# A language-model layer on eight cores: Gram matrices a unit later, single weight loads, earlier scores, paired vector steps, and a tail that turns its activations

## The chip, the cores and the metric

The kernel runs on all 8 cores of one Trainium2 chip. Every core runs the same program on its own inputs; no data passes between cores while it runs. The metric is the device time in microseconds (us) of the slowest core. A core has five engines with queues of their own: TensorE (PE in the profile, its weight loads PEld), VectorE (DVE), ScalarE (ACT), GpSimd (POOL) and SyncE (SP, which here only issues transfers). They wait for each other through semaphores.

## What is computed

One layer over 16 sequences of 128 tokens, 256 channels. Tokens are looked up in an adaptive table (a head of 2500 rows with 256 columns, tails with 64 or 16) and projected; then attention with 16 heads of 16 channels is added, and a quantized feed-forward part.

```python
h = _L0_tok_ref(x, ...)                       # gathered rows times head_w or a tail's matrix
h = h + _L0_attn_ref(_layernorm(h), Wq, bq, Wk, bk, Wv, bv)
h = h + _L0_ffn_ref(_layernorm(h), w1, conv_w, conv_b, w2)
# attention: the landmarks are the 128 tokens themselves, so the three kernels are one softmax S
V = K.T / max(sum(K, axis=-2))                # the maximum is over ALL sequences and heads
for _ in range(6):
    KV = K @ V
    V = 0.25 * V @ (13 I - KV @ (15 I - KV @ (7 I - KV)))
X = (kernel_1 @ V) @ (kernel_3 @ Value)
# feed-forward: act_quant, 256->1024 with ternary w1, depthwise conv of 3 taps, silu, act_quant, 1024->256
act_quant(x) = clip(round(x * s), -128, 127) / s,  s = 127 / max|x| over a token's channels
```

## The kernel before, in words

Each core gives out two sequences (`OWN`), but the maximum c of the column sums is over all 16, so every core computes all 16 softmaxes. A core takes the sequences in pairs and each sequence in two units of 8 heads, 32 units in all.

The **front** of a pair has steps of these kinds. T: four turned 128x128 blocks of gathered embeddings (`run_front`, line 551), copied by ScalarE (`embT_round`, L846) and, from the third pair on, split into an upper and a lower part by VectorE (L1068). H: the products with the projection (L567 in plain f32 for the first two pairs, L570 in three or two terms after them), then layer-norm statistics on VectorE (L1028, L1037, L1040), a power on GpSimd (`power`, L489) and the norm on VectorE (L1049). X: the turned norm (L580, ScalarE L858 or L860). Q and K: products (L590 plain, L593 in terms), copied with their bias by VectorE (L1076, L1082). V for the own pair only (L602).

A **unit** then has scores S (`scores`, L623), the row maximum on VectorE (L1099), eight exponentials on ScalarE (`exps`, L872), a reciprocal on VectorE (L1114) and column sums C on TensorE (`colsum`, L634). Scores of unit n+1 wait for the exponentials of unit n-1. Up to unit 3 the order of TensorE is the table `FIRST_STEPS`; VectorE's, ScalarE's and GpSimd's orders there are written out by hand (`POWER_AFTER` says behind which gather each power stands). From unit 3 on front steps are placed by how many units they come ahead (`FRONT`).

GpSimd issues the gathers of embeddings, a head row and a tail row for each sequence (`gather_heads` L469, `gather_tails` L475); the tail rows are masked into place by `place` (L417). SyncE loads the token ids, the projection, and behind the third sequence's tail gather Wq, Wk, Wv and the biases, which all count on one semaphore `wb_loaded` (L438 to L443).

For the two own sequences the softmaxes are kept in `S`. From unit `FIRST_GRAM` on, each unit has one `transpose_s` (four heads turned, L650, into `one2`), a copy on VectorE (`st_copy`, L1127) and one `gram` of the group before (L661: S turned times S, and S times the values, into `gy_banks`, two banks), copied by VectorE (`gy_copy`, L1121). There are eight such groups of four heads.

After the last unit come the **steps to c**: the maximum over one partition (L1210), a turn (L700), the maximum of that, its reciprocal, a product that spreads it (L703) and a copy (L1216), with fill products of `keep_clock` (L533, fp32 ones times ones, two passes each) between. VectorE then makes E from each Gram matrix (`e0`, L1223).

The **iteration** runs five rounds for each own sequence: E times E (`q_step`, L715), a copy on ScalarE (L912), a vector step (`w_step`, L1255), a product (`p_step`, L721) and a copy on ScalarE (L916), each for four groups of four heads. The sixth round is done on vectors: four steps, each with four groups g of `rows_step` (four products of 32 rows, L732, eight passes), `rows_copy` on ScalarE (L920), `cols_step` (one turn, L738) and `cols_copy` on VectorE (L1270, L1272, L1279). `last_step` interleaves them: the rows of group k, then the columns of group k-2. The feed-forward part of the first own sequence is spread over the second one's iteration; that of the second is the **tail**, which runs alone: norm and quantization (L1294 to L1324), `ff_inputs` (L753), `ff_hidden` (L762), dequantization (L1334), the convolution (half on TensorE with `taps`, L773; half on VectorE, L1341 and L1348), silu on ScalarE (L937, L967), the maximum over channels (`ff_pmax` L1357, turned at L779, L1362), its reciprocal (L1366) spread over the partitions (`ff_rows`, L784, copied at L942), scaling (L1372 on VectorE, L526 on GpSimd for the second half), clipping (L1377), rounding (L1381), `ff_out` (L790) and the sum (L1388).

## Time and profile before

| | us |
|---|---|
| median of 3 runs (lowest, highest) | 278.79 (277.91, 284.09) |
| the profiled execution's own time | 276.64 |
| its span on the slowest core, core 2 | 274.8 |
| spans of all cores | 267.2 to 274.8 |
| TensorE busy on core 2 | 256.0 (93%) |
| VectorE, ScalarE, GpSimd busy | 201.8, 170.1, 62.2 |

Times in the rows are microseconds from the start of a core's span. A row of a timeline gives start, duration, engine, line, operation, output and inputs, and in brackets how long the engine was idle before and what ended it.
### The profile page before, as it was taken

How to read it: one execution, taken by the hardware profiler on the slowest of the kernel's cores; microseconds unless marked ns; L12 is line 12 of the kernel's file. 1: busy time of each engine (PE TensorE's matmuls, PEld its weight loads, DVE VectorE, ACT ScalarE, POOL GpSimd, SP SyncE). 2: the span in 40 equal slices, each digit the busy share in tenths (PEclk: the TensorE clock that was granted, in tenths of full speed). 3: DMA queues.
4: the chain of work that ended last, by engine and by line, in shares of the span. 5: the costliest groups of instructions: out<-in, count | busy, mean ns of one | idle time of the engine just before them, and what ended most of it. 6: DMA issues, size and time to landing. Idle time of an engine off the chain costs nothing.

```text
span 274.8 us, 6532 instructions; the slowest of 8 cores (267.2 to 274.8 us)
## 1 busy us (share of the span) xinstructions
PE 256.0 (93%) x2491; PEld 215.0 (78%) x2491; DVE 201.8 (73%) x463; ACT 170.1 (62%) x667; POOL 62.2 (23%) x80
## 2 busy tenths in 40 slices
PE   8748899799999999999999899999999999999893
PEld 8646787577777787777777699999669999966881
DVE  5540689687889787788888597989747898655585
ACT  3100428788897959979998656666546567653130
POOL 6782488787101010125300000000000000000002
PEclk9985899999999999999999999999999999999999
DMA  3050000000000000000000820000000000000000
GB/s 78 4 139 4 2 4 4 4 2 5 4 0 4 2 0 4 0 2 4 0 2 0 226 86 0 0 2 0 2 2 0 4 0 2 1 21 2 0 2 20
DMA packets 5120, 4.40 MB, mean 16 GB/s; under 512 B 1980, under 2 KB 4832, under 8 KB 5088
## 3 DMA queue, kind: packets, MB, share of 16 engines
q1 hardware_dynamic: 3808, 3.83, 5.0%
q0 software_dynamic: 1280, 0.15, 0.6%
q8 instruction: 20, 0.33, 0.5%
q14 instruction: 12, 0.10, 0.1%
HBM read 6.19 MB, written 0.26 MB: 23 GB/s over the span
## 4 chain that ended last, share of the span: by engine, by line
PE 72%; DVE 10%; ACT 9%; issue 5%; DMA 1%; another core or an unknown queue 0%; DVEq 0%
PE sc L721 13%; PE sc L715 12%; PE sc L623 9%; ACT e_buf L872 6%; PE one L634 5%; PE pair L570 4%; PE sc L732 4%; PE pair L661 3%; PE sc L738 3%; PE pair L593 3%; PE pair L567 3%; PE sc L533 3%; PE sc L567 1%; PE one L551 1%; DVE pmax L1357 1%
## 5 line engine op out<-in xcount | busy, mean ns | idle before, releaser
L872 ACT ACTIVATE e_buf<-sc,nmax 128x128 f32<-128x128 f32 x224 | 79.1, 409 | 5.4 <-DVE nmax L1099 5.3
L872 ACT ACTIVATION_READ_ACCUMULATOR e_buf<-sc,nmax 128x1 f32 x224 | 55.5, 249 | 0.0
L1099 DVE TENSOR_REDUCE nmax<-sc 128x8 f32<-128x1024 f32 x32 | 39.0, 1220 | 7.4 <-PE sc L623 6.4
L721 PE MATMUL sc<-space,e_buf 128*128 128x128 f32 x320 | 38.0, 276 | 0.2 <-DVE space L1255 0.2
L623 PE MATMUL sc<-qk_space 32*128 32x256 f32 x256 | 36.2, 399 | 1.9 <-ACT e_buf L872 1.6
L715 PE MATMUL sc<-E 128*128 128x128 f32 x320 | 37.4, 275 | 0.0
L721 PEld LDWEIGHTS sc<-space,e_buf 128*128 128x128 f32 x320 | 36.7, 192 | 0.4 <-DVE space L1255 0.4
L715 PEld LDWEIGHTS sc<-E 128*128 128x128 f32 x320 | 36.5, 192 | 0.0
L1255 DVE SCALAR_TENSOR_TENSOR space<-E,e_buf 128x512 f32<-128x512 f32 x40 | 27.1, 690 | 10.6 <-ACT e_buf L912 10.5
L912 ACT ACTIVATE e_buf<-sc 128x512 f32<-128x512 f32 x40 | 23.9, 597 | 15.2 <-PE sc L715 15.2
L916 ACT ACTIVATE E<-sc 128x512 f32<-128x512 f32 x40 | 23.9, 598 | 13.8 <-PE sc L721 13.7
L623 PEld LDWEIGHTS sc<-qk_space 32*128 32x128 f32 x256 | 22.5, 184 | 8.6 <-issue 6.1
L523 POOL TENSOR_TENSOR rstd<-rstd,half 128x1 f32<-128x1 f32 x2 | 1.2, 589 | 119.9 <-DVE rstd L1303 119.9
L469 POOL DMA_INDIRECT space<-in_head_emb,idx_head x16 | 17.8, 1110 | 7.0 <-POOL tails L424 3.2
L634 PE MATMUL one<-e_buf,rz 128*32 128x128 f32 x448 | 18.0, 279 | 1.1 <-DVE rz L1114 1.1
L634 PEld LDWEIGHTS one<-e_buf,rz 128*32 128x32 f32 x448 | 10.5, 109 | 10.1 <-issue 8.5
L570 PE MATMUL pair<-w_part,embT 128*128 128x256 f32 x132 | 18.5, 289 | 0.0
L475 POOL DMA_INDIRECT tails<-in_tail_emb,idx_tail x16 | 16.4, 1027 | 4.6 <-issue 4.6
L489 POOL TENSOR_TENSOR rstd<-rstd,half 128x2 f32<-128x2 f32 x8 | 5.7, 717 | 50.8 <-DVE rstd L1040 50.7
L570 PEld LDWEIGHTS pair<-w_part,embT 128*128 128x128 f32 x132 | 16.4, 188 | 0.2 <-issue 0.2
L533 PE MATMUL sc<-ones 128*128 128x128 f32 x106 | 14.5, 301 | 1.2 <-POOL ones L460 1.2
L533 PEld LDWEIGHTS sc<-ones 128*128 128x128 f32 x106 | 14.0, 216 | 1.2 <-POOL ones L460 1.2
(189 smaller groups left out, 420.7 us busy)
## 6 DMA issues: line engine op xcount, KB each, us to landing
qk_space<-in_w SPq DMA_DIRECT2D x2, 1024.0 KB, 9.1
E<-in_wcat SPq DMA_DIRECT2D x1, 512.0 KB
space<-in_head_emb,idx_head POOLq DMA_INDIRECT x16, 2.3
tails<-in_tail_emb,idx_tail POOLq DMA_INDIRECT x16, 2.4
E<-in_wq SPq DMA_DIRECT2D x1, 256.0 KB
E<-in_wk SPq DMA_DIRECT2D x1, 256.0 KB
E<-in_wv SPq DMA_DIRECT2D x1, 256.0 KB
out<-y_out SPq DMA_DIRECT2D x2, 128.0 KB, 2.1
```

The source lines that it names most:

```text
L469: nc.gpsimd.indirect_dma_start(out=emb[:, n, 0:HEAD_W], out_offset=None, in_=head_emb, in_offset=bass.IndirectOffsetOnAxis(ap=idx_head[:, ...
L533: pe.matmul(at[:, 0:128], ones[:, :], ones[:, :], start=True, stop=True)
L570: mm = pe.matmul(h_of(p, part), embT[p % 2][x][:, c, cols], w_parts[y][:, c, :], start=(c == 0 and x + y == 0), stop=(c == 3 and y == 1))
L623: mm = pe.matmul(sc[:, j, t * 2 * L:(t + 1) * 2 * L], qT[p % 3][r, t, i * L:(i + 1) * L], kT[p % 3][r, t, :, i * L:(i + 1) * L], start=Tru ...
L634: mm = pe.matmul(one1[CW * k:CW * (k + 1), o:o + L], row_window(at, h), e[:, h, :], start=(at == 0 and h < 4), stop=(at == NUNITS - 1), sk ...
L715: mm = pe.matmul(sc[:, g, i * L:(i + 1) * L], E[:, b, g, i, :], E[:, b, g, i, :], start=True, stop=True)
L721: mm = pe.matmul(sc[:, g, i * L:(i + 1) * L], Q[:, g, i, :], W[:, g, i, :], start=True, stop=True)
L872: ins = act_e.activation(e[:, h, :], sc[:, j, o:o + L], ACT.Exp, bias=nmax[:, at % 2, h:h + 1], accum_out=rsum[:, at % 2, h:h + 1])
L912: act_e.activation(Q[:, g, :, :], sc[:, g, :].rearrange("p (i l) -> p i l", i=GH), ACT.Copy).then_inc(q_copied, 1)
L916: act_e.activation(E[:, b, g, :, :], sc[:, g, :].rearrange("p (i l) -> p i l", i=GH), ACT.Copy, scale=0.25).then_inc(e_copied, 1)
L1099: dve.tensor_reduce(nmax[:, at % 2, :], sc[:, 2 * u:2 * u + 2, :].rearrange("p j (i l) -> p (j i) l", i=4), AX.X, ALU.max, negate=True).th ...
L1255: dve.scalar_tensor_tensor(out=W[:, g, :, :], in0=E[:, b, g, :, :], scalar=3.0, in1=Q[:, g, :, :], op0=ALU.mult, op1=ALU.add).then_inc(w_r ...
```

## The change

Seven edits are made together.

1. **Grams.** `FIRST_GRAM` goes from 23 to 24. The last `transpose_s` stands behind the last column sums, and the last `gram` in place of five fill products after the product that spreads c. It writes two banks of `sc`, and the third group of the first iteration waits for its copy. The copies of the last turn and of the last two Grams are made by ScalarE, two of them ahead of and one behind its load of the silu table.
2. **Loads.** SyncE issues Wk and its bias behind the fourth sequence's tail gather, Wq behind the fifth's and Wv behind the sixth's, each with a semaphore of its own.
3. **First steps.** The table and the orders of ScalarE and VectorE are written anew, so that K, Q and the scores of the first pair come before the third pair's H. Three powers move on GpSimd's queue.
4. **Vector steps.** All work of `last_step` is on pairs of groups: one semaphore count, one ScalarE copy and one VectorE instruction for two groups (the last step keeps two subtractions), and TensorE runs all rows of a step, then all turns.
5. **Quantization** of the norm: reciprocal times rstd times 127 is one 1-wide step, and one of the two 256-wide scalings goes.
6. **Tail, convolution.** The middle tap of the VectorE half is made by ScalarE, and VectorE's first tap waits for it tile by tile.
7. **Tail, second quantization.** Each half of the activations is turned on TensorE (`ff_turn`), and VectorE takes the maximum over 512 from PSUM. The reciprocal's row stays in PSUM; VectorE scales both halves with it, GpSimd's part goes. Fill products: 24 become 16, 11 become 3, 4 stay and 6 are added.

```diff
-FIRST_GRAM = 23
+FIRST_GRAM = 24
...
-FIRST_STEPS = [("T", 0, 0), ("H", 0, 0), ("T", 1, 0), ("H", 1, 0), ("T", 0, 1), ("H", 0, 1), ("T", 1, 1), ("H", 1, 1), ("T", 0, 2),
...
+FIRST_STEPS = [("T", 0, 0), ("H", 0, 0), ("T", 1, 0), ("H", 1, 0), ("T", 0, 1), ("H", 0, 1), ("T", 1, 1), ("X", 0, 0), ("H", 1, 1),
...
-POWER_AFTER = {("tails", 4): 0, ("heads", 6): 1, ("heads", 9): 2, ("tails", 12): 3}
+POWER_AFTER = {("heads", 4): 0, ("heads", 6): 1, ("tails", 9): 2, ("tails", 12): 3}
...
-            sp.wait_ge(tails_loaded[2], 16)
-            for at, src in ((WQ_AT, wq), (WK_AT, wk), (WV_AT, wv)):
-                sp.dma_start(w_whole[:, at:at + KC, :], src.rearrange("(c p) n -> p c n", p=128)).then_inc(wb_loaded, 16)
...
+            sp.wait_ge(tails_loaded[3], 16)
+            sp.dma_start(w_whole[:, WK_AT:WV_AT, :], wk.rearrange("(c p) n -> p c n", p=128)).then_inc(wk_loaded, 16)
+            sp.dma_start(bk_sb[:, :], bk).then_inc(wk_loaded, 16)
+            sp.wait_ge(tails_loaded[4], 16)
+            sp.dma_start(w_whole[:, WQ_AT:WK_AT, :], wq.rearrange("(c p) n -> p c n", p=128)).then_inc(wq_loaded, 16)
...
-                if 0 <= k < NOWN:
+                if 0 <= k < NOWN - 1:
                     transpose_s(k)
             colsum(NUNITS - 1)
+            transpose_s(NOWN - 1)
...
             pe.matmul(one1[:, 128:129], minus[:, :], cone[0:1, 1:2], start=True, stop=True).then_inc(cb_ready, 1)
-            keep_clock(5)
+            gram(NOWN - 1)
...
+                    elif g == 2:
+                        pe.wait_ge(gy_copied, NOWN)
...
-                order = [(s, g) for s in range(LAST) for g in range(NG)]
-                lag = 2
-                for k in range(len(order) + lag):
-                    if k < len(order):
-                        rows_step(b, *order[k])
-                    if k >= lag:
-                        cols_step(b, *order[k - lag])
+                for s in range(LAST):
+                    for j in range(PAIRS):
+                        rows_step(b, s, j)
+                    for j in range(PAIRS):
+                        cols_step(b, s, j)
...
+            def ff_turn(f, half):
+
+                pe.wait_ge(dequant_ready, 2 * f + half + 1)
+                pe.wait_ge(silu_ready, 2 * f + half + 1)
+                for c in range(4):
+                    mm = pe.transpose(pair1[:, half, c * L:(c + 1) * L], act[:, 4 * half + c, :], ident[:, :])
+                mm.then_inc(silu_turned, 1)
...
-            keep_clock(24)
+            keep_clock(16)
             ff_inputs(f)
             ff_hidden(f)
             ff_conv(f)
-            keep_clock(11, one1)
-            ff_max(f)
+            keep_clock(3, one1)
+            ff_turn(f, 0)
             keep_clock(4, one1)
+            ff_turn(f, 1)
+            keep_clock(6, one1)
             ff_rows(f)
...
+            gy_copy(NOWN - 2)
+            st_copy(NOWN - 1)
             act_e.activation(warm[:, :], ones[:, 0:1], ACT.Silu)
+            gy_copy(NOWN - 1)
...
-                step(dve.tensor_scalar(xh2[:, :], xh2[:, :], rs, ainv[:, 0:1], ALU.mult, ALU.mult))
+                step(dve.tensor_scalar(afac[:, :], ainv[:, 0:1], rs, 127.0, ALU.mult, ALU.mult))
+                done()
+                step(dve.tensor_scalar(xh2[:, :], xh2[:, :], afac[:, 0:1], 127.0, ALU.mult, ALU.min))
...
-            ff_conv0(f, 1)
-            ff_conv(f, 0, 1)
+            for c in range(HC // 2, HC):
+                dve.wait_ge(conv_begun, c - HC // 2 + 1)
+                ins = dve.scalar_tensor_tensor(out=act[:, c, :], in0=hid[:, c, 0:L], scalar=cw_sb[:, c, 0:1], in1=act[:, c, :],
+                                               op0=ALU.mult, op1=ALU.add)
+            step(ins)
             ff_conv(f, 2, 1)
-            ff_pmax(f, 0)
-            ff_pmax(f, 1)
-            ff_scale2(f)
-            ff_scaled(f, 0)
+            for part in range(2):
+                dve.wait_ge(silu_turned, part + 1)
+                step(dve.tensor_reduce(amaxes[:, part:part + 1], pair1[:, part, :], AX.X, ALU.max, apply_absolute_value=True))
```

How it moves instructions is seen at three places. TensorE in the ramp, from the second half of the second pair's embeddings on; `space` is gathered embeddings (T), `E,G` the plain H, `xhat` X, `G,E` Q or K, `w_part,embT` H in terms, `qk_space` scores. Before:

```order
L551 MATMUL sc<-ident,space 128x128 x4
L567 MATMUL pair<-E,G 128x256 x4
L551 MATMUL one<-ident,space 128x128 x4
L580 MATMUL pair<-ident,xhat 128x128 x4
L590 MATMUL one<-G,E 128x256 x4
L551 MATMUL sc<-ident,space 128x128 x4
L590 MATMUL sc<-G,E 128x256 x4
L570 MATMUL pair<-w_part,embT 128x256 x22
L580 MATMUL one<-ident,xhat 128x128 x4
L623 MATMUL sc<-qk_space 128x256 x4
L590 MATMUL pair<-G,E 128x256 x4
L623 MATMUL sc<-qk_space 128x256 x4
```

Now:

```order
L556 MATMUL sc<-ident,space 128x128 x4
L585 MATMUL one<-ident,xhat 128x128 x4
L572 MATMUL pair<-E,G 128x256 x4
L595 MATMUL pair<-G,E 128x256 x4
L556 MATMUL one<-ident,space 128x128 x4
L595 MATMUL sc<-G,E 128x256 x4
L585 MATMUL sc<-ident,xhat 128x128 x4
L556 MATMUL one<-ident,space 128x128 x4
L628 MATMUL sc<-qk_space 128x256 x4
L575 MATMUL pair<-w_part,embT 128x256 x11
L628 MATMUL sc<-qk_space 128x256 x4
L595 MATMUL pair<-G,E 128x256 x4
```

The X of the first pair stands ahead of the second pair's last H; K and Q follow, and the first scores come before any H in terms.

TensorE in the vector steps of an own sequence; `sc<-E,Y` and `sc<-E,vec` are rows, `sc<-ident,rows` the turns. Before:

```order
L721 MATMUL sc<-space,e_buf 128x128 x16
L732 MATMUL sc<-E,Y 32x128 x12
L738 MATMUL sc<-ident,rows 128x128
L732 MATMUL sc<-E,Y 32x128 x4
L738 MATMUL sc<-ident,rows 128x128
L732 MATMUL sc<-E,vec 32x128 x4
L738 MATMUL sc<-ident,rows 128x128
```

Now:

```order
L731 MATMUL sc<-space,e_buf 128x128 x16
L743 MATMUL sc<-E,Y 32x128 x16
L750 MATMUL sc<-ident,rows 128x128 x4
L743 MATMUL sc<-E,vec 32x128 x16
L750 MATMUL sc<-ident,rows 128x128 x4
L743 MATMUL sc<-E,vec 32x128 x16
```

Sixteen products of rows stand together, then four turns; before, four products and one turn took turns sixteen times.

VectorE in the tail, from the dequantization (`space<-pair,rowsc`) on. Before:

```order
L1334 TENSOR_TENSOR space<-pair,rowsc 128x4x128 x2
L1341 TENSOR_SCALAR space<-space,cw_sb,cb_sb 128x128 x4
L1348 SCALAR_TENSOR_TENSOR space<-space,cw_sb 128x128 x8
L1357 TENSOR_REDUCE pmax<-space 128x128 x2
L1362 TENSOR_REDUCE amax<-one 128x1
L1364 TENSOR_SCALAR aclip<-amax 128x1
L1366 RECIPROCAL ainv<-aclip 128x1
L1328 TENSOR_SCALAR adeq<-aclip,wmean 128x1
L1372 TENSOR_TENSOR space<-space,rowsc 128x512
L1377 TENSOR_SCALAR space<-space 128x512
L1381 TENSOR_SCALAR act_q<-space 128x512
L1377 TENSOR_SCALAR space<-space 128x512
```

Now:

```order
L1375 TENSOR_TENSOR space<-pair,rowsc 128x4x128 x2
L1506 SCALAR_TENSOR_TENSOR space<-space,cw_sb 128x128 x4
L1389 SCALAR_TENSOR_TENSOR space<-space,cw_sb 128x128 x4
L1512 TENSOR_REDUCE amaxes<-pair 128x1 x2
L1514 TENSOR_SCALAR aclip<-amaxes 128x1
L1516 RECIPROCAL ainv<-aclip 128x1
L1369 TENSOR_SCALAR adeq<-aclip,wmean 128x1
L1418 SCALAR_TENSOR_TENSOR space<-space,sc 128x512
L1424 TENSOR_SCALAR space<-space 128x512
L1428 TENSOR_SCALAR act_q<-space 128x512
L1418 SCALAR_TENSOR_TENSOR space<-space,sc 128x512
L1424 TENSOR_SCALAR space<-space 128x512
```

The four scalings with a bias (`cb_sb`) and the two reductions to `pmax` are gone, two reductions from the turned bank pair stand instead, and the second half's scaling, GpSimd's before, is VectorE's.

## Rows read from the trace of the kernel before

**Rows 1.** Span and granted clock of three of the eight cores.

```profile
core 2: 274.8 us, clock 0.981
core 3: 273.0 us, clock 0.977
...
core 7: 267.2 us, clock 0.996
```

**Rows 2.** Core 2 in stretches: us, busy us (instructions) of each engine, granted clock, DMA.

```profile
0.00:34.40 34.40, 26.82 (x131) 22.81 (x131) 15.94 (x59) 7.88 (x11) 20.25 (x29) 0.85 0.20 45
...
252.80:272.40 19.60, 15.94 (x142) 14.42 (x140) 14.39 (x40) 2.93 (x8) 2.36 (x2) 1.00 0.00 1
```

**Rows 3.** Timeline of core 2, ScalarE's third copy of embeddings.

```profile
19.04 0.60 ACT L846 ACTIVATE G<-sc 128x512 f32<-128x512 f32 x1 [5.77 <-remote]
```

**Rows 4.** The page's DMA issues: out, in, queue, count, us to landing.

```profile
tails<-in_tail_emb,idx_tail POOLq DMA_INDIRECT x16, 2.4
```

**Rows 5.** Chain that ended last on core 7: start us, us, what.

```profile
13.83 4.84 DMA tails<-in_tail_emb,idx_tail
...
20.30 1.99 PE pair L567 x8
...
31.20 1.09 PE sc L623 x8
...
47.48 0.65 PE one L634 x16
```

**Rows 6.** Timeline of core 2 at the end of the exponentials.

```profile
154.35 1.28 ACT L908 ACT_TABLE_LOAD   x1
154.36 0.20 DVE L1114 RECIPROCAL rz<-rsum 128x8 f32<-128x8 f32 x1 [1.04 <-ACT e_buf L872]
...
158.30 3.74 PE L715 MATMUL sc<-E 128*128 128x128 f32 x32
```

**Rows 7.** Timeline of core 2 in the vector steps of the first and second sequence.

```profile
196.37 0.43 PE L732 MATMUL sc<-E,vec 128*32 128x128 f32 x8
...
196.73 0.33 PE L738 MATMUL sc<-ident,rows 128*128 128x128 f32 x1
196.87 0.28 ACT L920 ACTIVATE rows<-sc 128x128 f32<-128x128 f32 x1 [0.34 <-PE sc L732]
...
197.10 0.29 DVE L1270 SCALAR_TENSOR_TENSOR vec<-Y,sc 128x128 f32<-128x128 f32 x1 [0.33 <-PE sc L738]
...
242.88 0.86 PE L732 MATMUL sc<-E,Y 128*32 128x128 f32 x24
```

**Rows 8.** Groups by line and form on core 2: count, busy us, mean ns, idle before.

```profile
L1099 DVE TENSOR_REDUCE nmax<-sc 128x8 f32<-128x1024 f32 x32 | 39.0, 1220 | 7.4 <-PE sc L623 6.4 <-issue 0.6
...
L1255 DVE SCALAR_TENSOR_TENSOR space<-E,e_buf 128x512 f32<-128x512 f32 x40 | 27.1, 690 | 10.6 <-ACT e_buf L912 10.5
...
L924 ACT ACTIVATE aT<-one 128x256 bf16<-128x256 bf16 x2 | 0.8, 380 | 5.9 <-PE one L753 5.9
```

**Rows 9.** Timeline of core 2 in the tail after the last vector step.

```profile
252.34 5.52 PE L533 MATMUL sc<-ones 128*128 128x128 f32 x48
...
256.10 0.29 DVE L1324 TENSOR_SCALAR a_q<-xh 128x256 bf16<-128x256 f32 x1
...
257.70 0.28 PE L753 MATMUL one<-ident_b,a_q 128*128 128x128 bf16 x2
...
260.43 1.11 DVE L1341 TENSOR_SCALAR space<-space,cw_sb,cb_sb 128x128 f32<-128x128 f32 x4
...
263.81 1.99 DVE L1357 TENSOR_REDUCE pmax<-space 128x128 f32<-128x512 f32 x2
...
267.87 0.69 DVE L1372 TENSOR_TENSOR space<-space,rowsc 128x512 f32<-128x512 f32 x1 [0.61 <-ACT rowsc L942]
...
268.60 1.37 DVE L1377 TENSOR_SCALAR space<-space 128x512 f32<-128x512 f32 x1
...
271.93 0.48 DVE L1388 SCALAR_TENSOR_TENSOR y_out<-one,adeq,h 128x256 f32<-128x256 f32 x1 [0.71 <-PE one L790]
```

More of the change, by code:

```diff
@@ L673, in _ @@
                 if step == ("K", 0, 0):
-                    pe.wait_ge(wb_loaded, 16 * N_WB)
+                    pe.wait_ge(wk_loaded, 32)
+                if step == ("Q", 0, 0):
+                    pe.wait_ge(wq_loaded, 32)
                 if step[0] == "S":
@@ L958, in _ @@
                 for s in range(LAST):
-                    for g in range(NG):
-                        rows_copy(b, s, g)
+                    for j in range(PAIRS):
+                        rows_copy(b, s, j)
             f = OWN - 1
@@ L1278, in cols_copy @@
                             dve.wait_ge(y_copied, b)
-                    ins = dve.tensor_tensor(channels(h2[:, :], g), channels(h_own[:, b, :], g), by_tile(cols), ALU.subtract)
+                    for g in (2 * j, 2 * j + 1):
+                        ins = dve.tensor_tensor(channels(h2[:, :], g), channels(h_own[:, b, :], g), by_tile(cols[:, g % 2]), ALU.subtract)
                 ins.then_inc(cols_copied, 1)
@@ L1372, in ff_scaled, with ff_scaled_by @@
                 step(dve.tensor_tensor(a, a, rowsc[:, 1, :].unsqueeze(1).to_broadcast([128, 4, L]), ALU.mult))
+            def ff_scaled_by(row, half):
+                a = act[:, 4 * half:4 * half + 4, :]
+                step(dve.scalar_tensor_tensor(out=a, in0=a, scalar=127.0, in1=row.unsqueeze(1).to_broadcast([128, 4, L]),
+                                              op0=ALU.mult, op1=ALU.mult))
             def ff_clipped(half):
@@ L1447, in _ @@
                 for s in range(LAST):
-                    for g in range(NG):
-                        cols_copy(b, s, g)
+                    for j in range(PAIRS):
+                        cols_copy(b, s, j)
             f = OWN - 1
```

144 lines of the change are left out of this document (85 added, 59 removed), and 6 rows, old and new, of the table FIRST_STEPS.

## The prediction, made before the run

> **What bounds the kernel now.** The metric is the slowest core, so the spans of all cores come first [rows 1]: 267.2 to 274.8 us on the same program. The stages of the slowest, core 2, show where [rows 2]: up to 34.4 us its granted clock averages 0.85, in the tail it is 1.00; so the ramp is where cores part, and I read the 7.6 us between cores 2 and 7 as made there. Core 2's ScalarE stood idle 5.77 us ahead of its third copy without an engine of its core to blame [rows 3], TensorE starved behind it, and its clock fell to the lower level, 1.2 GHz. On core 7 a tail gather took 4.84 us in the chain [rows 5], where the median of all is 2.4 [rows 4]. Both happen while Wq, Wk and Wv, 0.26 MB each, and the biases come in at once.
>
> In the units TensorE and ScalarE take turns as the bound. At their end it is ScalarE: the last reciprocal waits 1.04 us for exponentials [rows 6]. The iterations are TensorE back to back and are not touched. The vector steps are bound by TensorE's alternation: rows start at 196.37, a turn 0.36 later, the next rows 0.26 after that [rows 7], 0.62 a group, 2.48 a step. The tail, 19.6 us, is one thread of small work over all engines, with the clock full [rows 2].
>
> **The change, part by part.** The sum is made against the profiled execution: own time 276.64, which is its span 274.8 and 1.84 around it. The median of the runs, 278.79, lies 2.15 above it.
>
> **Grams and c: 0.1 gained.** TensorE's part of the units loses one turn and one Gram, but the chain ends in exponentials [rows 6], and only what makes scores come sooner counts. The unit that loses its Gram already waits for ScalarE, whose eight exponentials fill it; so nothing comes sooner. The last turn fits into the wait for the maximum. The last Gram (eight passes) stands in for ten fill passes at 0.115 each (5.52 over 48, [rows 9]), within 0.2 us. ScalarE has two copies, a last turn's copy and the table load of 1.28 us [rows 6] to do: from the last reciprocal at 154.36 on they end near 159.3 (the last Gram is issued by 158.4, and its two copies take 0.9), and the iteration that starts at 158.30 [rows 6] wants its third group at about 160.1. Bounds: 0.5 gained if TensorE was what held the units, 0.8 lost if ScalarE comes that late.
>
> The Trainium skill, "ScalarE: Activation LUTs", section "What ACT_TABLE_LOAD costs", adds a drain of about 1.38 us behind the load of 1.28, 2.66 together. By that, an estimate, the last copy would end at 160.7 and the third group lose 0.6. The load's own 1.28 is what the trace has; no row of it shows a drain.
>
> **Vector steps: 1.5 gained.** TensorE's 16 row passes of a pair: 0.07 for the switch (0.36 less 8 x 0.036, from 24 passes in 0.86) and 16 x 0.036, 0.65; the second pair is issued by 1.23. ScalarE starts 0.50 behind the start of eight passes, 0.14 behind their issue [rows 7]; a copy of 256 elements takes 0.38 [rows 8]: pair one is copied from 0.79 to 1.17, pair two from 1.37 to 1.75. Turns of pair one: 1.23 to 1.60 (0.26 and 0.115). VectorE starts 0.37 behind a turn's start plus 0.115, at 1.72, and needs 0.42 for 256 elements (between 0.29 for 128 [rows 7] and 0.69 for 512 [rows 8]): 2.14. The turns of pair two wait for ScalarE, 1.80, and VectorE is through by 2.71. The next step's rows can start at 2.19, with their second pair after 2.84, so 2.19 is the period against 2.48. Three starts give 0.87; the last step's pair of subtractions gives 0.1 back: 0.75 for a sequence, 1.5 for two. Bounds: TensorE alone would need about 1.7 (gain of 2.3 a sequence); if the pairs don't overlap, some 2.8 (loss of 1.0 a sequence). I take the worked chain.
>
> **Tail: 2.4 gained.** Counted from the statistics of the last vector step, which start at 252.8:
> - Before, the norm's rounding ends at 256.39, but TensorE turns it only at 257.70, behind 24 fill products of 5.52 us that started at 252.34 [rows 9]. Sixteen take 3.7 and end at about +3.2. One 256-wide scaling less and one 1-wide step more give +3.48 for the rounding. The turn starts at +3.53 instead of +4.91: 1.4.
> - The middle tap, 1.11 [rows 9], goes to ScalarE. VectorE's first tap waits for one tile, some 0.37 and two handovers, 0.45: 0.7. If ScalarE's tiles came slower than VectorE's 0.29 the rest would wait; copies of that width come in 0.28 even alone.
> - From the end of the taps to the scaling it was 3.98 (two reductions of 1.99 started at 263.81, scaling at 267.87). Now, with the turn at +3.53, taps end at +9.0 and the silu behind them at +9.7 (dequantization ends 2.73 behind the turn, 260.43 - 257.70, then 0.45 and eight taps of 0.29). TensorE's first turned half starts behind three fill products at +9.25; four fill products (0.92) stand ahead of the second, so it starts at +10.6. VectorE's reduction of 512 takes 0.65 (half of 1.22, [rows 8], and some fixed part): +11.9. Three small steps: +12.35. The row's turn waits for six fill products to +12.4, scaling at +12.75: 3.76, 0.2 gained. The fill products decide here; without them the second half would be 0.8 sooner.
> - From the scaling to the end it was 4.54, with one clipping of 1.37 beside GpSimd [rows 9]. Now two times (0.69, 0.43, 0.43), 0.62 of products and 0.48 of sum, 4.4 with handovers: 0.1. The two GpSimd steps that shared the time are paid back by VectorE's second scaling.
>
> Together 2.4. Bounds: 1.2 if only the 24 products count; 3.4 if the fill products and turns overlap better.
>
> **Ramp, what every core gets: 1.6 gained.** With no weights in flight the fourth tail gather lands in 2.4 instead of 4.84 [rows 4, 5]. Core 7's last plain H of the second pair, at 20.30 [rows 5], then starts at 19.6, ScalarE's copy being its bound. K follows without a gap, Q at 24.0 (Wq lands about then), and the scores, which stood behind 22 passes of H, start at 26.9 instead of 31.20, once VectorE has copied Q. From there TensorE has the same list of work, so most of the 4.3 is only order: by my list the column sums of the third unit, at 47.48 [rows 5], come at 45.9. Bounds: 0 if VectorE's queue (K's copy behind a gather) or Wq's landing eats it; 3 if both wait nowhere.
>
> **Ramp, what the slowest core gets: 1.8 gained.** If the hold of rows 3 is the load's doing, core 2 falls back among the others. The next slowest, core 3, had the lowest clock of the three [rows 1], for reasons that I leave as they are: 274.8 less 273.0. Bounds: 0, and 6 if holds vanish from all cores.
>
> Sum: 0.1 + 1.5 + 2.4 + 1.6 + 1.8 = 7.4. That makes 269.2 for the profiled execution and 271.4 for the median.
>
> **Rivals.**
> - **The holds stay and the vector steps gain nothing.** Rows 3 names no cause, and a pair's copies may queue. Left are 0.1 + 2.4 + 1.6 = 4.1: 274.7. For it: core 7 issued the same loads and was not held. Against it: its gather was slow in just that stretch.
> - **The ramp of the slowest becomes core 7's.** Then 7.6 instead of 1.8: 265.6. For it: core 7's clock was 0.996 [rows 1]. Against it: it needs eight cores at once.
> - **Wq and Wv come too late.** Each now waits for a gather that itself shares the rings; two waits of 1 us ahead of Q take 2.0: 273.4.
> - **The other side: the clock falls in the tail.** Fill products go from 45 to 35, and turns replace vector work. If TensorE idles more at +3.2 to +3.5 and around the halves, and drops to 1.2 GHz before the hidden products, its passes take 0.23 each: the 24 tap passes end at +12.2, and from there the chain is TensorE's alone: 13 fills 6.0, two halves 1.8, the row 0.7, so the scaling starts at +20.7 instead of +12.75; the last products add 0.6. That is 8.6 on my tail: 280.0. It decides once the clock is gone before the taps; lost behind the second half it costs some 2. For it: core 2's idle of some 3.5 us in the ramp did it [rows 2, 3]. Against it: the tail ran at 1.00 with TensorE busy 15.94 of 19.60 [rows 2], and no new gap is over 1 us.
>
> The Trainium skill has a rule that would make this the case: "TensorE: Matmul & The Clock Gate", "Part 4: PE-mode transpose", says that turns don't count as busy for the clock as products do. In the vector steps only four passes of 36 are turns, in the halves of the tail all eight. By that rule the tail would end with the price above.
>
> **How the numbers follow.** Chances: forecast 0.5, holds stay 0.22, ramp of core 7 0.13, late weights 0.1, lower clock 0.05. The time is the forecast's, 271.4. Its own terms spread by about 2.5; the range for 8 in 10 goes to the two next cases, 266.0 to 275.8. About 2% (5.6 us) is what a measurement tells from no change, so faster needs under 273.2: most of the forecast's 0.5 (0.45), the 0.13, and 0.1 of the others, about 0.7; slower by 2% would need over 284.4, 0.03; the rest 0.27.
>
> **What would show it.** In the profile of the changed kernel: a tail gather of 2.4 at 14 us; first scores about 27 on an undisturbed core; no ScalarE idle of 5 us behind its second copy; rows of one vector step 2.2 behind those of the step before; the iteration's start about 0.1 nearer to the last exponentials; the tail 17.2 us from the statistics to the sum, at full clock, with two reductions of 0.65. I am wrong if a vector step takes 2.5 or more, if a core is still held near 16 us, or if the tail's granted clock is below 0.9.

## The result and the profile after

The changed kernel takes 269.54 us as a median of 4 (269.32 to 278.07), the kernel before, run beside it, 278.66. The ratio is 0.968, 95% interval 0.964 to 0.972: faster. The profiled execution took 269.65 us around a span of 267.8, against 276.64 and 274.8 before, so 7.0 us of its own time are to be explained; the median moved by 9.1, because the profiled execution of before lay 2.1 below its median and the one of after lies at it. In some runs further down part of the cores ran at a lower clock for long stretches; of those runs I read only cores and stretches that did not.

Span and granted clock of the cores after the change, the lines that answer to [rows 1]:

```profile
core 1: 267.8 us, clock 0.991
core 2: 264.1 us, clock 0.998
core 3: 265.9 us, clock 0.999
...
core 7: 261.4 us, clock 1.000
```

The slowest is now core 1, and core 2, the slowest before, is 10.7 us shorter. Core 1's timeline of ScalarE shows why it is last (start, us, engine, line, operation, in brackets the idle time before and what ended it):

```profile
11.15 0.60 ACT L867 ACTIVATE G<-pair 128x512 f32<-128x512 f32 x1 [4.79 <-remote]
16.39 0.60 ACT L867 ACTIVATE G<-one 128x512 f32<-128x512 f32 x1 [4.64 <-remote]
21.19 0.60 ACT L867 ACTIVATE G<-sc 128x512 f32<-128x512 f32 x1 [4.20 <-PE sc L556]
```

The first two are the same kind of hold as [rows 3], but ahead of its first and second copy, when no weight load had been issued yet (Wk's was issued at 16.32): ScalarE started them 1.56 and 2.16 behind the end of the turn that they copy, where on core 7 it is 0.03 or 0.04. The third copy is late for another reason, and TensorE's row ahead of it shows it:

```profile
17.04 3.36 PE L572 MATMUL sc<-E,G 128*128 128x256 f32 x8 [2.36 <-ACT G L867]
```

Eight passes of H take 1.99 at full clock. Here TensorE had been busy 0.37 us of 2 from 14.3 to 16.3, its granted clock from 17 to 19 us was 0.63, and the same passes took 3.36. So a hold can cost twice: by its own length, and by the lower clock that follows it.

The undisturbed core 7, TensorE's timeline of the ramp, answers to [rows 5]:

```profile
19.54 1.99 PE L572 MATMUL pair<-E,G 128*128 128x256 f32 x8 [0.25 <-ACT G L867]
...
27.17 1.13 PE L628 MATMUL sc<-qk_space 32*128 32x256 f32 x8 [0.34 <-ACT G L879]
...
46.20 0.65 PE L639 MATMUL one<-e_buf,rz 128*32 128x128 f32 x16 [0.39 <-DVE rz L1154]
```

H at 19.54 instead of 20.30, first scores at 27.17 (its timeline of before has 31.13), the third unit's column sums at 46.20 instead of 47.48. The maximum for c follows 1.33 sooner than before on this core (146.46, 147.79), and 2.23 sooner in the mean of cores 4 to 7 (146.93, 149.16). These are single profiles: in the kernels further down whose ramp is the same instructions (the runs on the Grams, the fill products and the tap), core 7 reaches this maximum between 146.63 and 148.95 and core 1 between 151.04 and 153.52, so a difference of a microsecond on one core proves nothing by itself.

The end of the exponentials on core 7, answering to [rows 6]:

```profile
145.49 0.20 DVE L1154 RECIPROCAL rz<-rsum 128x8 f32<-128x8 f32 x1 [1.03 <-ACT e_buf L893]
...
147.63 1.28 ACT L944 ACT_TABLE_LOAD   x1
...
148.75 2.74 DVE L1263 SCALAR_TENSOR_TENSOR E<-G,ninvc,ident 128x512 f32<-128x512 f32 x4 [0.28 <-DVE ninvc L1256]
148.92 0.20 ACT L944 ACTIVATE warm<-ones 128x1 f32<-128x1 f32 x1
149.49 0.60 ACT L934 ACTIVATE G<-sc 128x512 f32<-128x512 f32 x1 [0.37 <-PE sc L666]
149.56 3.84 PE L725 MATMUL sc<-E 128*128 128x128 f32 x32
149.99 0.22 ACT L934 ACTIVATE Y<-sc 128x64 f32<-128x64 f32 x1
```

From the last reciprocal to the first product of the iterations it is 4.07 us, and was 3.94. VectorE's first E starts 0.43 behind the start of the copy of the negative inverse of c (148.32); on every core of before this is 0.19 or 0.20. ScalarE is through at 150.21, 0.65 behind the start of the iteration, and TensorE waits nowhere for it. ScalarE's next instruction starts 0.01 behind the table load.

TensorE in the vector steps of core 1's second sequence, answering to [rows 7]:

```profile
239.81 1.08 PE L743 MATMUL sc<-E,Y 128*32 128x128 f32 x32
240.96 0.88 PE L750 MATMUL sc<-ident,rows 128*128 128x128 f32 x4
241.91 1.08 PE L743 MATMUL sc<-E,vec 128*32 128x128 f32 x32
243.06 0.88 PE L750 MATMUL sc<-ident,rows 128*128 128x128 f32 x4
244.01 1.09 PE L743 MATMUL sc<-E,vec 128*32 128x128 f32 x32
```

The period is 2.10, by rows at 241.91 and 244.01. From the first rows to the tail's statistics it is 8.76 (248.57 - 239.81), and was 9.91 (252.79 - 242.88).

Core 1 in the tail, answering to [rows 9]:

```profile
248.57 0.43 DVE L1335 BATCH_NORM_STATS2 stats<-h 128x6 f32<-128x256 f32 x1
...
252.08 0.28 PE L764 MATMUL one<-ident_b,a_q 128*128 128x128 bf16 x2
...
253.50 1.29 DVE L1375 TENSOR_TENSOR space<-pair,rowsc 128x512 f32<-128x512 f32 x2 [1.48 <-PE pair L773]
...
254.89 1.65 ACT L1004 ACTIVATE space<-space,cb_sb,cw_sb 128x128 f32<-128x128 f32 x4 [1.93 <-DVE space L1375]
255.42 1.50 DVE L1506 SCALAR_TENSOR_TENSOR space<-space,cw_sb 128x128 f32<-128x128 f32 x4 [0.62 <-ACT space L1004]
...
256.96 1.14 DVE L1389 SCALAR_TENSOR_TENSOR space<-space,cw_sb 128x128 f32<-128x128 f32 x4
...
259.17 0.60 PE L798 MATMUL pair<-ident,space 128*128 128x128 f32 x4
...
261.36 0.69 DVE L1418 SCALAR_TENSOR_TENSOR space<-space,sc 128x512 f32<-128x512 f32 x1 [0.30 <-PE sc L803]
...
265.19 0.48 DVE L1435 SCALAR_TENSOR_TENSOR y_out<-one,adeq,h 128x256 f32<-128x256 f32 x1 [0.71 <-PE one L809]
```

From the statistics to the sum: 16.62, on all eight cores; before it was 19.12 to 19.14.

So the 6.74 by which the slowest core's sum comes sooner (271.93 less 265.19) split at marks that every core has: up to c's maximum 2.43 (155.34 on core 2, 152.91 on core 1), from there to the first E 0.24 lost, from E to the tail's statistics 2.03 gained (95.41 to 93.38), tail 2.52. The rest of the 7.0 lies behind the sum.

### The profile page after: what moved, and what is told of

Its sections match the earlier page's. It is cut to its first block, busy times and chain, and to the rows that moved or that the text cites. A ratio compares the mean times of both kernels' runs of the same rounds, so it can differ in the third digit from the quotient of the medians.

```text
span 267.8 us, 6456 instructions; the slowest of 8 cores (261.4 to 267.8 us)
## 1 busy us (share of the span) xinstructions
PE 249.2 (93%) x2467; PEld 211.8 (79%) x2467; DVE 196.4 (73%) x442; ACT 171.1 (64%) x659; POOL 60.4 (23%) x79
## 4 chain that ended last, share of the span: by engine, by line
PE 72%; DVE 9%; ACT 9%; issue 4%; another core or an unknown queue 4%; DMA 1%; SPq 0%; DVEq 0%
PE sc L731 13%; PE sc L725 13%; PE sc L628 9%; PE pair L575 6%; PE one L639 5%; ACT e_buf L893 4%; PE pair L598 4%; PE pair L666 3%; PE sc L743 3%; DMA E<-in_wcat 1%; PE sc L750 1%; PE pair L572 1%; DVE nmax L1139 1%; PE pair L595 1%
## 5 line engine op out<-in xcount | busy, mean ns | idle before, releaser
L949 ACT ACTIVATE e_buf<-sc 128x512 f32<-128x512 f32 x40 | 23.9, 597 | 12.5 <-PE sc L725 12.5
L478 POOL DMA_INDIRECT space<-in_head_emb,idx_head x16 | 17.1, 1070 | 6.9 <-POOL tails L430 3.2
L484 POOL DMA_INDIRECT tails<-in_tail_emb,idx_tail x16 | 17.0, 1062 | 4.2 <-issue 4.2
L538 PE MATMUL sc<-ones 128*128 128x128 f32 x80 | 12.5, 329 | 1.2 <-POOL ones L469 1.2
L598 PE MATMUL pair<-xT,w_part 128*128 128x256 f32 x96 | 13.4, 288 | 0.0
```

The costliest lines, as they stand in the source:

```text
L478: nc.gpsimd.indirect_dma_start(out=emb[:, n, 0:HEAD_W], out_offset=None, in_=head_emb, in_offset=bass.IndirectOffsetOnAxis(ap=idx_head[:, ...
L598: mm = pe.matmul(ps[:, t * PT:(t + 1) * PT], w_parts[x][:, at + c, t * 128:(t + 1) * 128], xT[y][:, c, :], start=(c == 0 and x + y == 0), ...
L949: act_e.activation(Q[:, g, :, :], sc[:, g, :].rearrange("p (i l) -> p i l", i=GH), ACT.Copy).then_inc(q_copied, 1)
```

## The experiments

**The loads.** The changed kernel with the burst of before (Wq, Wk, Wv, then the biases):

```diff
-            sp.wait_ge(tails_loaded[3], 16)
+            sp.wait_ge(tails_loaded[2], 16)
...
-            sp.wait_ge(tails_loaded[4], 16)
...
-            sp.wait_ge(tails_loaded[5], 16)
```

> The changed kernel with the loads of Wq, Wk, Wv and the biases issued at once behind the third tail gather, as before; order and everything else stay changed. Theory A, the prediction's: the holds of ScalarE behind its second copy and the slow gather are the load's doing. Then cores 0 and 2 are held about 5 us ahead of their third copy again, core 7's gather takes 4.8 us, and the time is some 1.8 above the changed kernel's 269.5. Theory B: the order alone makes the gain, and the burst costs nothing: no hold at the third copy, 269.5 within 0.5. Theory C: holds come from something else, and stay on core 1 ahead of the first two copies in either case.

271.2 us (269.56 to 272.9; ratio 0.970, 0.940 to 1.000, too wide to use). Core 1's span is 267.8 as after the change, core 7's 262.1, core 4's 264.8 and not 261.7. ScalarE on core 2:

```profile
13.27 0.60 ACT L865 ACTIVATE G<-one 128x512 f32<-128x512 f32 x1 [2.52 <-PE one L554]
17.42 0.60 ACT L865 ACTIVATE G<-sc 128x512 f32<-128x512 f32 x1 [3.55 <-PE sc L554]
```

Of theory A the half on the holds fell: with the whole load in flight the third copy comes at 17.42, and at 17.39 with single loads. Its half on the gather came true. The chain of core 7 has the slow tail gather again (13.74, 4.66 us), and ScalarE's fourth copy waits for it; here with the burst, then in the changed kernel:

```profile
19.37 0.60 ACT L865 ACTIVATE G<-sc 128x512 f32<-128x512 f32 x1 [3.08 <-PE sc L554]
...
18.89 0.60 ACT L867 ACTIVATE G<-sc 128x512 f32<-128x512 f32 x1 [2.52 <-PE sc L556]
```

H follows at 20.30 in place of 19.54, and c's maximum at 147.14 in place of 146.46; on core 4 the fourth copy comes at 20.36, not 18.89. On the slowest core, core 1, the burst costs nothing.

The converse is the kernel before with single loads:

```diff
-            sp.wait_ge(tails_loaded[2], 16)
+            sp.wait_ge(tails_loaded[3], 16)
...
+            sp.wait_ge(tails_loaded[4], 16)
...
+            sp.wait_ge(tails_loaded[5], 16)
```

> The kernel before with nothing changed but the loads: Wk behind the fourth tail gather, Wq behind the fifth, Wv behind the sixth, each with its own semaphore. Theory A: the holds of cores 0 and 2 ahead of the third copy go, a gather takes 2.4 us, and the slowest core gains 1.8 to 3: 276 to 277. Theory B (order makes the gain): 278.7 within 1, or slower, since the old order wants Wk and Wq together at 24 us.

282.15 us as a median of 11 (275.4 to 286.18), beside 282.23, and the times scatter too widely to be compared. The early rows can: cores 0 and 2 made their third copy at 18.95 and 18.80. The holds stay without the burst. The slow gather goes: on each of cores 4 to 7 the fourth copy comes at 18.88 or 18.89, and H at 19.53 or 19.54, where the kernel before has 19.55 to 20.46 and 20.20 to 21.11. So in the old order too the single loads give H its 19.5.

**GpSimd's order.** The changed kernel with its first power step where it was:

```diff
-POWER_AFTER = {("heads", 4): 0, ("heads", 6): 1, ("tails", 9): 2, ("tails", 12): 3}
+POWER_AFTER = {("tails", 4): 0, ("heads", 6): 1, ("tails", 9): 2, ("tails", 12): 3}
```

> The changed kernel with the first power step of GpSimd behind the fifth tail gather again, as before, and not behind the fifth head gather. On core 1 GpSimd stood 5.12 us for the variance, and the fifth tail gather, and behind it the load of Wq, were issued at 22.45 and 25.11. Theory D: that wait makes the held core slower than it need be; then Wq is issued some 4 us sooner on core 1, its first scores come at about 30.5 in place of 32.70, and the time falls by 1 to 2, to about 268; core 7 loses about 0.5. Theory E: core 1's scores wait for its late H and X alone, and the time stays at 269.5 or rises by 0.5.

271.92 us (269.27 to 272.63). Core 0:

```profile
13.37 0.60 ACT L867 ACTIVATE G<-one 128x512 f32<-128x512 f32 x1 [2.52 <-PE one L556]
19.00 0.60 ACT L867 ACTIVATE G<-sc 128x512 f32<-128x512 f32 x1 [5.04 <-remote]
```

This was neither D nor E, and the time's interval (ratio 0.948 to 0.999) is too wide to use. Core 1's first scores came at 31.91, not at 30.5, and c's maximum at 152.08 (152.91 after the change, less than what one core scatters). But cores 0 and 2 were held again, at 19.00 and 18.78, and lost 2.4 and 3.1 up to the maximum (152.35 and 152.25, from 149.91 and 149.18); with the step in its new place no other variant of the changed kernel has them later than 151.04 and 150.31, at full clock and with the gathers as they are. So I formed theory H and tried it on the kernel before:

```diff
-POWER_AFTER = {("tails", 4): 0, ("heads", 6): 1, ("heads", 9): 2, ("tails", 12): 3}
+POWER_AFTER = {("heads", 4): 0, ("heads", 6): 1, ("heads", 9): 2, ("tails", 12): 3}
```

> The kernel before with one edit: GpSimd's first power step stands behind the fifth head gather, so the fifth tail gather follows it and is not issued while the first pairs are turned. Theory H, from the runs so far: in three kernels that issue this gather ahead of the power step cores 0 and 2 made their third copy on ScalarE at 18.8 to 19.0 us, with the weights in one burst or single; in the kernels that issue it behind they made it at 17.6 at the latest. Then here cores 0 and 2 copy at 17.6 or sooner, and the slowest core gains 1 to 1.5: 277. Theory A (the load's burst holds them): still 18.8, 278.7.

275.87 us against 278.25, ratio 0.992 (0.988 to 0.996): sooner beyond the noise, by less than 2%. Core 0 of it:

```profile
12.66 0.60 ACT L846 ACTIVATE G<-one 128x512 f32<-128x512 f32 x1 [2.52 <-PE one L551]
17.54 0.60 ACT L846 ACTIVATE G<-sc 128x512 f32<-128x512 f32 x1 [4.28 <-remote]
```

As H had it: 17.54, and 17.45 on core 2, in place of 18.77 and 19.04. The holds of these cores get shorter and don't go: the copies still start 1.80 and 1.09 behind the end of their turns. One moved power step gives 2.4 us between the medians; core 1, held ahead of copies one and two, is the slowest now (273.9).

**What holds ScalarE.** Twelve one-element copies ahead of its stream:

```diff
+            act_e.wait_ge(ones_ready, 1)
+            for k in range(12):
+                act_e.activation(shift[:, k:k + 1], ones[:, 0:1], ACT.Copy)
             round_weights(0)
```

> The changed kernel with twelve copies of one element on ScalarE ahead of its rounding of the first weights, in time in which it idles (2.0 to 5.3 us). Theory F: ScalarE is held on die 0 by something in its own stream of instructions; then the hold ahead of core 1's first and second copy (4.79 and 4.64 us idle) moves to another copy or goes, and the time with it by 1 to 3 us either way. Theory G: it is held by something outside its stream (another engine's late event, another core): the same two copies are held at about 11.1 and 16.3 us, and the time stays at 269.5.

269.44 us (269.02 to 272.63). Core 1:

```profile
11.89 0.60 ACT L868 ACTIVATE G<-pair 128x512 f32<-128x512 f32 x1 [4.96 <-remote]
12.54 3.78 PE L573 MATMUL sc<-E,G 128*128 128x256 f32 x8 [2.52 <-issue]
...
17.21 0.60 ACT L868 ACTIVATE G<-one 128x512 f32<-128x512 f32 x1 [4.73 <-issue]
```

The first copy is held as before, some 0.7 later: its place in ScalarE's stream is not what decides. For it G holds. The second is as late, but not held: it starts 0.03 behind the end of its turn, and what makes it late is that TensorE, at a granted clock of 0.50 from 12.5 to 16.3 us, took 3.78 for the eight passes of H.

The gathers, held back:

```diff
+                if n == 3:
+                    pool.wait_ge(embT_copied, 2)
                 gather_heads(n)
```

> The changed kernel with GpSimd waiting, ahead of the fourth head gather, until ScalarE has made its second copy. The gathers that are otherwise issued between 12.6 and 15 us are late by about 0.8 on an undisturbed core. Theory I: the holds of core 1 ahead of the second copy come from gathers in flight; then its second copy comes 3.1 behind the first, as on an undisturbed core, and not 4.6 to 6. Theory J: they come from something else: core 1 is held ahead of its second copy all the same, and its span grows by the delay of the gathers or not at all.

One run, 271.9 us. ScalarE on core 3, then ScalarE and TensorE on core 2:

```profile
11.05 0.60 ACT L869 ACTIVATE G<-pair 128x512 f32<-128x512 f32 x1 [3.45 <-remote]
14.17 0.60 ACT L869 ACTIVATE G<-one 128x512 f32<-128x512 f32 x1 [2.52 <-PE one L558]
...
9.60 0.60 ACT L869 ACTIVATE G<-pair 128x512 f32<-128x512 f32 x1 [2.20 <-PE pair L558]
10.25 3.23 PE L574 MATMUL sc<-E,G 128*128 128x256 f32 x8 [0.24 <-ACT G L869]
14.38 0.60 ACT L869 ACTIVATE G<-one 128x512 f32<-128x512 f32 x1 [4.18 <-PE one L558]
```

Core 3's second copy comes 3.12 behind the first, where it was 5.22; core 1's 4.24, where it was 5.24; core 0 has no hold. The second copies of cores 1 and 2 are late without a hold: they start 0.04 behind the end of their turns, and TensorE ahead of them, at the lower clock (0.50 on core 1, 0.51 on core 2), took 2.70 and 3.23 for H's eight passes. In this run no second or third copy, on any of the eight cores, starts more than 0.04 behind its turn, and in each of the other thirteen profiles a second or third copy on cores 0 to 3 is held by more than 1 us. The first copies, which the edit can't reach, are held on cores 1 and 3 (2.31 and 1.55). That speaks for theory I, by a single profile; by what means the gathers hold ScalarE, and why cores 0 to 3 alone are concerned, stays open. The time does not profit, for later gathers (on core 7 the fourth head gather is issued at 14.04, not 12.54) make every core later (cores 4 to 7 reach c's maximum at 149.77 in the mean, in place of 146.93).

**The vector steps.** The changed kernel with single groups:

```diff
-                    for j in range(PAIRS):
-                        rows_step(b, s, j)
-                    for j in range(PAIRS):
-                        cols_step(b, s, j)
+                order = [(s, g) for s in range(LAST) for g in range(NG)]
+                lag = 2
```

with the copies of rows and columns for one group each.

> The changed kernel with its vector steps by single groups again (rows and turns alternating, copies of 128 elements), all else changed. In the profiled pair the block from the first sequence's statistics to the second's took 46.4 before and 45.2 after, 1.15 less a sequence where I had worked out 0.75. If the pairing alone does it, the block is 46.4 again and the time 2.3 above the changed kernel's: about 271.8. If the new period comes from elsewhere (the copies' place, the tail's edits), the block stays near 45.2. By my own worked chain it would be 1.5: 271.0.

278.4 us as a median of 4 (274.34 to 289.07), too scattered to be compared. On cores 2, 3, 6 and 7, whose granted clock is 0.994 and above, the first E to the first statistics takes 49.08 (48.20 after the change), from there to the second statistics 46.33 (45.17): 2.04 together. That is all that the changed kernel gained in this stretch.

**The Grams.** The old placement in the changed kernel:

```diff
-FIRST_GRAM = 24
+FIRST_GRAM = 23
...
-            gram(NOWN - 1)
+            keep_clock(5)
```

with the last copies on VectorE.

> The changed kernel with the Grams one unit earlier again: the last turn and Gram inside the units, their copies on VectorE, ten fill products ahead of the first iteration. Forecast on record: the change's placement gains 0.1. The profiles say it lost: on every core the first pass of E starts 0.43 behind the copy of the negative inverse of c in place of 0.19, and on core 7 the second iteration starts 11.32 in place of 11.09 behind the last reciprocal. So I expect that undoing it gains 0.2: 269.3, with E's start 0.19 behind again. Rival: with the other edits in place the last Gram inside the units now holds the exponentials, and undoing it costs 0.1 to 0.5.

272.25 us as a median, from 268.32 to 287.64; the marks are finer. E starts 0.19 behind the copy on every core again: 0.24 regained. From the third unit's column sums to c's maximum cores 4 to 7 take 100.35 in the mean, after the change 100.29; from E on nothing differs. Two other kernels with the new placement have 100.36 and 100.41 there, so in the units it gives nothing that shows; at c it takes 0.24.

**The tail.** The old count of fill products:

```diff
-            keep_clock(16)
+            keep_clock(24)
             ff_inputs(f)
```

> The changed kernel with 24 calls of fill products again ahead of the tail's first turn, in place of 16. By the prediction's term the turn of the rounded input comes 1.4 later and the time rises by 1.4, to 270.9; the tail from statistics to sum takes 18.0 in place of 16.6. Rival: the input is ready only shortly before, so that less than 0.7 comes back.

271.76 us, ratio 0.977 (0.972 to 0.981). The tail takes 18.13 to 18.15 on all cores, 1.52 more. The rounded input was ready at 250.14 on core 1 and turned at 251.72.

No fill products behind the taps:

```diff
-            keep_clock(3, one1)
             ff_turn(f, 0)
-            keep_clock(4, one1)
             ff_turn(f, 1)
-            keep_clock(6, one1)
             ff_rows(f)
-            keep_clock(6, one1)
```

> The changed kernel without the 19 calls of fill products behind the tail's taps (3, 4, 6 and 6). Theory of the prediction: they decide when the second half is turned, and without them it comes 0.8 sooner, the time falls by about 0.8, to 268.7, if the clock stays. Rival, the other side of the forecast: TensorE idles and its clock falls, and the last turns and products at 1.2 GHz take twice as long: products of the output 0.6 more, the turns 0.4, so no gain or a loss of up to 1.

269.95 us, ratio 0.968 (0.963 to 0.973), as after the change. Core 1, TensorE's turn of the second half, and VectorE's scaling and sum:

```profile
259.05 0.63 PE L798 MATMUL pair<-ident,space 128*128 128x128 f32 x4 [0.47 <-ACT space L1004]
...
261.26 0.69 DVE L1414 SCALAR_TENSOR_TENSOR space<-space,sc 128x512 f32<-128x512 f32 x1 [0.30 <-PE sc L803]
...
264.45 1.03 PE L809 MATMUL one<-w_q,act_q 128*128 128x256 bf16 x4 [0.48 <-DVE act_q L1424]
265.52 0.48 DVE L1431 SCALAR_TENSOR_TENSOR y_out<-one,adeq,h 128x256 f32<-128x256 f32 x1 [1.13 <-PE one L809]
```

and core 1 in stretches (the column before the last two is the granted clock):

```profile
260.00:262.00 2.00, 0.32 (x1) 0.13 (x1) 1.59 (x6) 0.00 (x0) 0.00 (x0) 1.00 0.00 0
262.00:264.00 2.00, 1.04 (x4) 0.44 (x4) 1.90 (x5) 0.00 (x0) 0.00 (x0) 0.52 0.00 0
264.00:266.00 2.00, 1.03 (x4) 0.43 (x4) 0.87 (x2) 0.00 (x0) 0.00 (x0) 0.50 0.00 0
```

The turn came at +10.34 (259.05 - 248.71) instead of +10.60, 0.26 sooner, not 0.8, since the silu ended only at +10.2. Then TensorE, busy 0.32 of 2 us, went to 1.2 GHz and its last four products took 1.03 instead of 0.61: the tail takes 16.81 to 16.96, 0.2 to 0.3 more. The other side of the forecast exists; it sits behind the taps, where it is cheap.

The middle tap on VectorE again:

```diff
-            for c in range(HC // 2, HC):
-                act_e.activation(act[:, c, :], hid[:, c, 1:L + 1], ACT.Identity, scale=cw_sb[:, c, 1:2], bias=cb_sb[:, c:c + 1]).then_inc(conv_begun, 1)
...
+            ff_conv0(f, 1)
+            ff_conv(f, 0, 1)
```

> The changed kernel with the middle tap of the tail's second half on VectorE again. The prediction gave this move 0.7. In the profile of the changed kernel ScalarE's tiles took 0.41 each and VectorE waited for each of them (first wait 0.63, taps of 0.375 in place of 0.285), so the taps end 9.53 behind the statistics; with twelve taps of VectorE alone from the same dequantization I get 6.22 + 1.11 + 8 x 0.285 = 9.6. If that is right, the tail stays at 16.6 within 0.1 and the time at 269.5; if the prediction's 0.7 is right, the tail takes 17.0 or more (the fill products hide what is under 0.4).

269.94 us, ratio 0.970 (0.966 to 0.974), tail 16.62 on all cores. Core 1, whose statistics are at 249.17:

```profile
255.43 1.11 DVE L1379 TENSOR_SCALAR space<-space,cw_sb,cb_sb 128x128 f32<-128x128 f32 x4
...
256.58 2.31 DVE L1386 SCALAR_TENSOR_TENSOR space<-space,cw_sb 128x128 f32<-128x128 f32 x8
```

Eight taps take 2.31 here and 2.68 (255.42 to 258.10) with ScalarE's help; the taps end at +9.72 in place of +9.53. The move is worth 0.19, and the fill products hide that.

**The best of these together:**

```diff
-            keep_clock(4, one1)
+            keep_clock(3, one1)
             ff_turn(f, 1)
-            keep_clock(6, one1)
+            keep_clock(5, one1)
```

and the Grams' old placement.

> The changed kernel with the Grams' old placement, which starts E 0.24 sooner behind c's maximum, and one call of fill products less ahead of the tail's second turn (3 in place of 4, so that it starts with the silu's end at +10.4 in place of +10.6) and one less ahead of the row's turn. Expected: tail 16.4 in place of 16.62, 0.24 at E's start, together 0.45 less than the changed kernel on every core: 269.0 as a median, with the clock at full. Rival: the clock falls as it did without any fill products, and the tail takes 16.8.

269.62 us (268.58 to 272.45), ratio 0.970 (0.965 to 0.976): in the median no faster that can be measured. Each part did what was expected (E 0.19 behind the copy, tail 16.41 at full clock), 0.45 in sum. In the profiled pair they are there: core 1's maximum for c came at 152.93, where it was 152.91, and its sum at 264.76 in place of 265.19; the own time is 269.20 in place of 269.65. In the medians the ramp's scatter covers them: core 7, a core without a hold, reached the maximum at 148.51 in place of 146.46.

## Why the prediction was right, and where it was not

The forecast of 271.4 lies 1.9 above the median; its 7.4 off the own time was 7.0. Between the medians it was 9.1. The stages behind the ramp give 4.3 of that on every core (2.03 and 2.52 less 0.24), so the ramp gave some 4.8 between the medians and 2.4 in the profiled pair, against 3.4 forecast. That the sum fits the profiled pair so well is partly luck: terms that were too large and too small cancel, and the slowest core's ramp alone scatters by 2.5. Point by point:

- **Grams and c: 0.1 gained; it was some 0.2 lost.** The step that failed is that the iteration would start nearer to the last exponentials: it starts 0.13 further from them (4.07, 3.94), and of E's 0.24 nothing is made good behind it, for from E to the first statistics it is 48.20 or 48.21 in either placement. ScalarE's side held: its copies ended in time, and undoing the move changed nothing behind E. What I did not have was the 0.24 ahead of E on VectorE, which goes with the old placement. E's wait is on two semaphores, and the one of the Gram copies is now raised by two engines; that this is why was only argued. The rule of the Trainium skill ("ScalarE: Activation LUTs", "What ACT_TABLE_LOAD costs") would have ScalarE idle some 1.38 us behind the load; this trace has 0.01, and the third group did not wait.
- **Vector steps: 1.5; it was 2.03.** The mechanism is right (single groups bring back 2.04), the size not. The period is 2.10, not 2.19. My three equal starts were too simple too. On core 7 from first rows to the iteration it is 8.61 and was 9.56: the first step loses 0.49 (2.29 against 1.80, since its rows stood three in a row before), the next two gain 0.37 each, the last 0.71.
- **Tail: 2.4; it was 2.52.** The turn at +3.51 (+3.53 forecast), the second half's turn at +10.60 (+10.6), the scaling at +12.79 (+12.75). The step from 24 to 16 calls of fill products is worth 1.52 (1.4). The terms inside were not all right: the middle tap is worth 0.19 and not 0.7. It named what would go wrong (ScalarE's tiles slower than 0.29) and took 0.28 from copies of that width; with scale and bias the tiles came every 0.41 and VectorE waited 0.62 ahead of the first. So taps ended at +9.53, not +9.0, the slack that I ascribed to the fill products was 0.26 and not 0.8, and they hid the miss.
- **Ramp, every core: 1.6; it was 1.33 on core 7.** H, first scores and sums came within 0.3 of 19.6, 26.9 and 45.9. The step from the slow gather to H is shown both ways: on core 7 H stands at 20.30 with the burst and at 19.53 or 19.54 without it, in either order. At c's maximum the loads are worth 0.7 by the burst's run, less than what one core scatters; the rest is the order, which no run undid alone.
- **Ramp, slowest core: 1.8; it was 1.1** (2.43 less 1.33). The size is near by luck, for the cause was wrong: the hold is not the load's doing. The burst in the new order does not bring it back; single loads in the old order do not take it away. What shortens it is that GpSimd's power step now stands ahead of the fifth tail gather, a line of the change to which I gave no term; alone it takes 2.4 off the median of the kernel before. It may have a price: on core 1 GpSimd waits 5.12 for it. With the step in its old place core 1's first scores came at 31.91; in the kernel with the twelve small copies, whose core 1 made its first two copies at the same times, they came at 32.68. But at c's maximum only 0.19 of that is left (152.08, 152.27).
- **I had said that I would be wrong if a core was still held near 16 us.** One was, core 1 to 16.39, and its second copy came at 16.1 or later in every kernel of the study, by a hold or by the low clock that follows one. By that test the reason for the last term had fallen with the first profile.
- **The rivals.** That the holds stay and the vector steps gain nothing: its first half came true, its second not. Late weights: ScalarE waited 3.66 for Wq on core 7, to 23.64, but the Q products started at 23.66, not later than the 24.0 forecast. The clock: 1.00 through the tail with the change's fill products; 0.5 once they are gone, behind the second half, where it cost 0.4 (16.81 less the 16.38 that the earlier scaling would have given) and not some 2; the rule of the Trainium skill ("TensorE: Matmul & The Clock Gate", "Part 4: PE-mode transpose") cannot be told apart here, for between the turns TensorE stood idle.

## What to carry to other kernels

Where eight cores run one program, read each core's ramp and not the slowest alone: the slowest changed from core 2 to core 1, and a gain of 0.45 that every core has does not show in a median of six runs. Run the same ramp several times before a difference on one core is believed: here one core scatters by up to 2.5 between kernels with the same ramp. Look behind a late copy for what its producer did: after a hold TensorE's clock was lower on core 1, and the next copy was late with no hold of its own. Give each line of an order table a term of its own, also the small one on an engine that hardly works. And price a step that is handed to another engine by rows with the same operands (scale, bias), with the rate at which its tiles come.

## What the runs showed that I had not expected

- ScalarE on cores 0 to 3 starts a copy late, by up to 3.8 us behind the end of its turn, in the first 20 us without any cause in the trace of its core; on cores 4 to 7 the first four copies are never more than 0.04 behind. On core 1 the first copy is held in all fourteen profiles (1.5 to 3.8) and the second always late, in seven of them held by more than 1 us, in the others mostly behind a TensorE at 1.2 GHz, which took up to 3.78 for passes of 1.99. On cores 0 and 2 the third copy came at 18.8 to 19.0 in the three kernels with the fifth tail gather ahead of the first power step, and at 17.8 at the latest in the rest. Twelve more instructions on ScalarE leave the first hold where it is; with the gathers held back the holds of second and third copies were gone, in one profile.
- VectorE's first instruction behind two waits started 0.43 or 0.44 behind the start of the one that it needed in the nine kernels in which a second engine raised one of the semaphores, and 0.19 or 0.20 in the five in which VectorE alone did, on 8 of 8 cores in each kernel. No run changed this alone.
- Behind the tail's second turn TensorE was busy 0.32 in 2 us and fell to 1.2 GHz; the same four products then took 1.03 in place of 0.61.
